# Scores of a cross-attention kernel: the place of the seventh Strassen product among its neighbours

## The chip, the cores and the metric

One core of a Trainium2 chip runs the kernel. The metric is the device time of one execution in microseconds (us), the median of the runs shown. Engines are called by their names: TensorE (PE in the profile, its weight loads PEld), VectorE (DVE), ScalarE (ACT), GpSimd (POOL) and SyncE, which issues the DMAs (SPq).

## What is computed

The reference is one gated cross-attention layer on 4 batches of 1024 rows of width 1024, with 2048 context rows of width 512:

```python
memory_proj = jnp.einsum('bme,de->bmd', memory, W_mem)
scores = jnp.einsum('bnd,bmd->bnm', hidden_states, memory_proj) / jnp.sqrt(jnp.float32(D))
attn = jax.nn.softmax(scores, axis=-1)
memory_context = jnp.einsum('bnm,bmd->bnd', attn, memory_proj)
gate_input = jnp.concatenate([hidden_states, memory_context], axis=-1)
gate = jax.nn.sigmoid(jnp.einsum('bnf,df->bnd', gate_input, W_gate) + b_gate)
fused = hidden_states + gate * memory_context
return _rmsnorm(fused, norm_w)
```

## The kernel before

The kernel never forms the projected memory. It multiplies the rows by W_mem first (Q, width 512), and the scores are then Q times the raw context. Every fp32 product is made of three passes of fp32r operands: an operand is split into a high part (a cast on ScalarE) and a low part (a subtraction on VectorE or GpSimd), and high x high, high x low and low x high are added up in PSUM.

Four stages follow one another: Q; a part of the gate; per batch the scores and then the products of the probabilities with the context; and the rest of the gate with the output. The change lies in the scores.

The scores of a batch are worked in two halves of 1024 context columns (h = 0 and 1), and each half in four pairs of units of 128 rows (k = 0 to 3). So there are 8 pairs per batch and 32 in all; this document numbers them G = 8b + 4h + k, from pair 0 to pair 31. The 256 x 1024 scores of a pair are made by a Strassen-Winograd scheme of seven products, numbered 1 to 7. Each is one call of `strassen` (L2034 to L2041), which is two contraction tiles by three passes, six matmuls of 128 x 512.

A pair has four PSUM banks, and the pairs alternate between banks 0 to 3 and 4 to 7 (`s_bank[k % 2]`; the profile's "banks0" and "banks1" are double banks of the one, "banks2" and "banks3" of the other). Where each product goes, and what stands between the products on the other engines, is this:

- Product 1 opens the first bank. ScalarE copies it into the third (`seed_b`, L1022, signal `copy_b`), so that product 4 may add to it there.
- Product 2 opens the fourth bank. ScalarE keeps a copy of it in SBUF (`keep_22`, L1035, signal `copy_22`).
- Product 3 is added to the first bank, and so must wait for `copy_b`. ScalarE then keeps a copy of that bank (`keep_12`, L1042, signal `copy_12`).
- Product 4 goes to the third bank, product 6 to the fourth (it waits for `copy_22`), product 5 to the first (it waits for `copy_12`).
- After product 6 VectorE adds the kept copy (`close_0`: L1566), takes the row maximum (L1551) and scales it (L1556 or L1559). ScalarE then makes the exponentials of unit 0 (`exps(k, 0)`, L1047, for h = 1 with a small one, L1052, behind).
- After product 5 VectorE adds the other kept copy into the second bank (`add_last`: L1576, signal `add_22`). Product 7 is added to the first bank after that. It belongs to the pair before: `scores` issues it within the next pair, and `close_1` (L1551 again) and `exps(k - 1, 1)` on ScalarE finish unit 1.

Each engine runs its instructions in the order in which they are written. On ScalarE a pair is: `seed_b`, `keep_22`, `fill(0)`, `keep_12`, `exps` of unit 1 of the pair before, `fill(1)`, `exps` of unit 0. On VectorE it is: `add_last` of the pair before, `fill(0)`, `close_1` of the pair before, `fill(1)`, `close_0`. The fills are work for coming pairs: high parts on ScalarE (L981, L1006, L1013), transposes (L1510) and low parts (L390) on VectorE. GpSimd makes sums and low parts of the left operands (L784 to L795). SyncE stores the exponentials (L573) and loads the raw context (L535).

Products 1 and 2 also wait for the exponentials of the pair two before (`exp_done`), whose banks they overwrite; with `L2037` is meant the matmul line of all seven products.

Of the kernel before, what the change touches and what calls it, by code (L numbers as in the profile page):

```python
# [20 lines left out]
def build(nc, x, mem, w_mem, w_gate, b_gate, norm_w, out):  # L21
# [28 lines left out]
    with ExitStack() as ctx:  # L50
# [139 lines left out]
        def w_region(H):  # L190
            return (H // 2 + H % 2) % 2
# [22 lines left out]
        def gemm(b, h, k):  # L214
            return GPB * b + PPB * h + k
# [4 lines left out]
        def left_of(b, h, k):  # L220
            if h == 0:
                return LPB * b + k
            return LPB * b + (pair_of(b, h, k) if k < 2 else k + 2)
# [17 lines left out]
        def left_operand(L, i):  # L241
            k = {A11: 0, A12: 1, S1: 0, S3: 1, S2: 2, S4: 3, A22: 0}[i]
            return left_group(L, 1 if i in (A11, A12) else 3 if i == A22 else 2)[:, :, CB * k:CB * (k + 1)]
# [1696 lines left out]
        def _(pe):  # L1940
# [93 lines left out]
            def strassen(ps, x, w, opens, closes, signal):  # L2034
                for t in range(CH):
                    for m, (a, b) in enumerate(PASSES):
                        mm = nc.tensor.matmul(ps, x[:, a, P * t:P * (t + 1)], w[:, b, t, :],  # L2037
                                              start=opens and t == 0 and m == 0,
                                              stop=closes and t == CH - 1 and m == len(PASSES) - 1,
                                              skip_group_check=True)  # L2040
                mm.then_inc(signal, 1)  # L2041

            def score_product(b, h, k, n):
                G, H, L = gemm(b, h, k), 2 * b + h, left_of(b, h, k)
                ca_bank, _, cb_bank, cf_bank = s_bank[k % 2]
                if k == 0:
                    pe.wait_ge(mt_ready, NPROD * H + n)
                if n in (1, 2, 7) and (h == 0 or k >= 2):
                    pe.wait_ge(uq_ready, 3 * L + {1: 1, 2: 2, 7: 3}[n])
                if n == 1:  # L2050
                    if b == 0 and h == 0 and k == 0:
                        pe.wait_ge(z_ev, (NPAIR - 1) * NEV + EV_S3)
                    elif h == 0 and k < 2:
                        if b > 0:
                            pe.wait_ge(am_ready, UPB * b - 1 + k)
                    else:
                        pe.wait_ge(exp_done[1], G - 1)
                if n == 2:
                    if b == 0 and h == 0 and k == 0:
                        pe.wait_ge(z_ev, NPAIR * NEV)  # L2060
                    elif h == 0 and k < 2:
                        if b > 0 and k == 0:
                            pe.wait_ge(pt_ready, UPB * b * MB)
                    else:
                        pe.wait_ge(exp_done[0], G - 1)
                if n == 3:
                    pe.wait_ge(copy_b, G + 1)
                if n == 6:
                    pe.wait_ge(copy_22, G + 1)
                if n == 5:  # L2070
                    pe.wait_ge(copy_12, G + 1)
                if n == 7:
                    pe.wait_ge(add_22, G + 1)
                ps = {1: ca_bank, 2: cf_bank, 3: ca_bank, 4: cb_bank, 5: ca_bank, 6: cf_bank, 7: ca_bank}[n]
                strassen(ps, left_operand(L, ORDER[n - 1]), c_w[w_region(H)][n - 1], n in (1, 2), n in (4, 6, 7),
                         s_prod[n])

            def scores(b, h, k):
                score_product(b, h, k, 1)
                score_product(b, h, k, 2)  # L2080
                if k:
                    score_product(b, h, k - 1, 7)
                elif h:
                    score_product(b, 0, PPB - 1, 7)
                for n in (3, 4, 6, 5):
                    score_product(b, h, k, n)

            def with_memory(b, i, g):
# [14 lines left out]
            for b in range(NB):  # L2103
                for h in range(2):
                    for k in range(PPB):
                        scores(b, h, k)
                for i in range(UPB):
                    for g in range(MB):
                        with_memory(b, i, g)
                        if i == 0 and g == 0:  # L2110
                            score_product(b, 1, PPB - 1, 7)
# [86 lines left out]
```

## Time and profile before

| | before |
|---|---|
| device time, median of 3 runs | 1512.55 us (1512.15 to 1512.95) |
| device time of the profiled execution | 1512.55 us |
| span of the profiled execution | 1510.7 us |
| matmuls | 6528, busy 1485.5 us |
| granted TensorE clock, mean | 0.998 |
| VectorE busy | 1180.4 us |
| ScalarE busy | 660.9 us |

The span runs from the first to the last instruction of the trace, and the device time is 1.85 us longer. A row of the timeline gives the start in us from the span's beginning, the duration, the engine, the line, and in brackets the idle time of the engine before it and what ended it. Rows of one form that follow one another are merged (x12 is twelve instructions). Weight loads run beside the matmuls, and a product's first weight load marks its start.

### The profile page before, as it was taken

To read this page: it belongs to the slowest core of one execution; us is meant where nothing else is said; L and a number is where in the kernel's file an instruction comes from. 1 tells how busy PE (TensorE), PEld (TensorE's weight loads), DVE (VectorE), ACT (ScalarE), POOL (GpSimd) and SP (SyncE) were. 2 spreads that over 40 slices of the span, in tenths; PEclk is the share of its full clock that TensorE was granted. 3 is DMA by queue.
4 is the path that set the end of the run, shared out by engine and by line. 5 is a ranking of instruction groups with operands and counts; after the bars stand their busy time and mean duration, and the time that the engine had idled before them with its cause. 6 is when DMAs were issued, how large, how long until landed. Compare 5 with 4: busy or idle time off the path is not lost.

```text
span 1510.7 us, 20134 instructions
## 1 busy us (share of the span) xinstructions
PE 1485.5 (98%) x6528; PEld 1224.9 (81%) x6528; DVE 1180.4 (78%) x1552; ACT 660.9 (44%) x1025; POOL 305.7 (20%) x262
## 2 busy tenths in 40 slices
PE   7999999999999989999999999999999999999997
PEld 6888888888888868888888888888888788888885
DVE  6555768777777888886778767886778989899997
ACT  4333332222222258444764277436744454444443
POOL 0000000000000295115532273207520011111111
PEclk9999999999999999999999999999999999999999
DMA  9999535333333369983699359972888445454542
GB/s 187 220 232 232 128 100 161 111 110 109 109 109 105 101 158 258 237 191 93 197 263 208 94 154 262 216 168 98 248 239 184 152 181 195 191 192 191 191 192 112
DMA packets 231181, 259.81 MB, mean 172 GB/s; under 512 B 34768, under 2 KB 178128, under 8 KB 230864
## 3 DMA queue, kind: packets, MB, share of 16 engines
q1 hardware_dynamic: 231120, 259.06, 61.5%
q8 instruction: 30, 0.49, 0.1%
q14 instruction: 31, 0.25, 0.1%
HBM read 170.92 MB, written 85.98 MB: 170 GB/s over the span
## 4 chain that ended last, share of the span: by engine, by line
PE 91%; DVE 3%; POOL 3%; DMA 1%; issue 1%; ACT 1%; SPq 1%; DVEq 0%; POOLq 0%; ACTq 0%
PE banks L1944 36%; PE banks L2117 20%; PE banks L1991 19%; PE banks L2037 16%; DMA prob_scratch<-prob 1%; POOL region_l L795 1%; DVE region_n L390 0%; DVE region_t L390 0%; DVE neg_max L1551 0%; POOL region_f L775 0%; POOL region_f L785 0%; POOL region_f L784 0%; SPq L347 0%; ACT prob L1047 0%; DVE region_f L1529 0%
## 5 line engine op out<-in xcount | busy, mean ns | idle before, releaser
L1944 PE MATMUL banks<-region_t,region_n 128*128 128x512 f32 x960 | 219.7, 391 | 8.3 <-DVE region_n L390 7.2
L1944 PEld LDWEIGHTS banks<-region_t,region_n 128*128 128x128 f32 x960 | 181.0, 189 | 46.5 <-DVE region_t L390 8.7
L775 POOL TENSOR_TENSOR region_f<-region_f 128x1024 f32<-128x1024 f32 x22 | 58.0, 2643 | 712.1 <-DVE region_f L1510 620.1
L390 DVE TENSOR_TENSOR region_t<-region_f,region_t 128x1024 fp32r<-128x1024 f32 (+2 forms) x95 | 142.1, 1514 | 65.4 <-ACT region_t L874 56.2
L1944 PE MATMUL banks<-region_n,region_l 128*128 128x512 f32 x768 | 174.7, 389 | 0.0
L1944 PE MATMUL banks<-region_t,region_l 128*128 128x512 f32 x768 | 174.7, 389 | 0.0
L1944 PEld LDWEIGHTS banks<-region_n,region_l 128*128 128x128 f32 x768 | 144.1, 188 | 29.9
L1944 PEld LDWEIGHTS banks<-region_t,region_l 128*128 128x128 f32 x768 | 144.1, 188 | 29.9
L1077 ACT CAST region_l<-banks 128x512 fp32r<-128x512 f32 x128 | 75.0, 586 | 171.7 <-PE banks L1944 85.3
L1991 PE MATMUL banks<-region_t,region_l 128*128 128x512 f32 x576 | 135.8, 389 | 0.0
L1991 PEld LDWEIGHTS banks<-region_t,region_l 128*128 128x128 f32 x576 | 108.1, 188 | 22.5
L2117 PE MATMUL banks<-region_t,region_l 128*128 128x512 f32 x480 | 120.6, 389 | 0.2 <-DVE region_l L390 0.2
L2117 PE MATMUL banks<-region_n,region_l 128*128 128x512 f32 x480 | 120.5, 389 | 0.0
L2037 PE MATMUL banks<-region_t,region_l 128*128 128x512 f32 x480 | 115.0, 391 | 4.4 <-POOL region_l L795 2.4
L939 ACT CAST region_l<-region_f 128x512 fp32r<-128x512 f32 x80 | 49.5, 623 | 158.7 <-PE banks L1991 146.5
L2037 PE MATMUL banks<-region_n,region_l 128*128 128x512 f32 x480 | 114.0, 390 | 0.4 <-DVE banks L1576 0.3
L390 DVE TENSOR_TENSOR region_l<-banks,region_l 128x512 fp32r<-128x512 f32 x128 | 86.5, 681 | 34.1 <-ACT region_l L1077 31.5
L2037 PEld LDWEIGHTS banks<-region_t,region_l 128*128 128x128 f32 x480 | 89.5, 188 | 25.3 <-issue 4.1
L390 DVE TENSOR_TENSOR region_n<-region_f,region_n 128x1024 fp32r<-128x1024 f32 (+3 forms) x102 | 102.7, 1026 | 5.2 <-ACT region_n L1013 2.8
L2037 PEld LDWEIGHTS banks<-region_n,region_l 128*128 128x128 f32 x480 | 89.9, 188 | 20.0 <-issue 1.4
L2117 PEld LDWEIGHTS banks<-region_t,region_l 128*128 128x128 f32 x480 | 90.0, 188 | 19.3 <-issue 0.6
L2117 PEld LDWEIGHTS banks<-region_n,region_l 128*128 128x128 f32 x480 | 90.0, 188 | 19.1 <-DVE region_f L1712 0.4
(126 smaller groups left out, 2393.4 us busy)
## 6 DMA issues: line engine op xcount, KB each, us to landing
region_f<-in_ctx SPq DMA_DIRECT2D x128, 256.0 KB, 5.6
region_f<-prob_scratch SPq DMA_DIRECT2D x160, 128.0 KB, 4.6
region_f<-in_x SPq DMA_DIRECT2D x64, 256.0 KB, 5.7
region_f<-in_x SPq DMA_DIRECT2D x128, 128.0 KB, 2.7
prob_scratch<-prob SPq DMA_DIRECT2D x32, 512.0 KB, 4.9
prob_scratch<-region_f SPq DMA_DIRECT2D x32, 512.0 KB, 3.7
region_f<-in_x SPq DMA_DIRECT2D x16, 1024.0 KB, 4.9
out<-region_f SPq DMA_DIRECT2D x31, 512.0 KB, 2.7
```

What stands on the lines that cost most here:

```text
L390: return nc.vector.tensor_tensor(dst, src, hi.bitcast(F32), ALU.subtract)
L775: nc.gpsimd.tensor_tensor(dst, a, b, ALU.subtract).then_inc(mt_sum, 1)
L795: nc.gpsimd.tensor_tensor(v[:, LO], q_group(L, n), v[:, HI].bitcast(F32), ALU.subtract).then_inc(uq_ready, 1)
L939: nc.scalar.copy(z_x[i][:, HI], quarter(z_f[i])).then_inc(z_hi, 1)
L1077: nc.scalar.copy(b_pt(HI, g), ps_t[g % 2]).then_inc(pt_hi, 1)
L1944: mm = nc.tensor.matmul(dst, lhs(a), rhs(b), start=first and n == 0, stop=last and n == len(PASSES) - 1)
L1991: mm = nc.tensor.matmul(ps[:], z_x[i][:, a, t, :], z_w[i][:, b, t, :], start=opens and t == 0 and n == 0, stop=closes and t == HT - 1 and ...
L2037: mm = nc.tensor.matmul(ps, x[:, a, P * t:P * (t + 1)], w[:, b, t, :], start=opens and t == 0 and m == 0, stop=closes and t == CH - 1 and ...
L2117: mm = nc.tensor.matmul(ps[:], x[:, a, P * t:P * (t + 1)], w[n][:, b, t, :], start=opens and t == 0 and m == 0, stop=closes and t == CH - ...
```

## The change

In `scores`, product 7 of the pair ahead was issued between products 2 and 3 of the pair at hand. Now it is issued between products 3 and 4. Nothing else differs: no instruction is added or dropped, and no wait is added to or taken from any product.

```diff
             def scores(b, h, k):
                 score_product(b, h, k, 1)
                 score_product(b, h, k, 2)
+                score_product(b, h, k, 3)
                 if k:
                     score_product(b, h, k - 1, 7)
                 elif h:
                     score_product(b, 0, PPB - 1, 7)
-                for n in (3, 4, 6, 5):
+                for n in (4, 6, 5):
                     score_product(b, h, k, n)
```

The first pair of a batch has no product 7 of another pair in it, so 28 of the 32 pairs change. The last product 7 of a batch stands in the stage behind and does not move.

TensorE's order in pair 5 (second half of batch 0, k = 1), before. The products in order are 1, 2, 7 of pair 4, 3, 4, 6, 5, and the six matmuls of each are one or two rows:

```order
L2037 MATMUL banks2<-region_n,region_l 128x512 [waits exp_done1]
L2037 MATMUL banks2<-region_n,region_l 128x512 x5
L2037 MATMUL banks3<-region_n 128x512 [waits exp_done0]
L2037 MATMUL banks3<-region_n 128x512 x5
L2037 MATMUL banks0<-region_n,region_l 128x512 [waits add_22,mt_ready]
L2037 MATMUL banks0<-region_n,region_l 128x512 x5
L2037 MATMUL banks2<-region_n 128x512 [waits copy_b]
L2037 MATMUL banks2<-region_n 128x512 x5
L2037 MATMUL banks3<-region_n,region_l 128x512 x6
L2037 MATMUL banks3<-region_n 128x512 [waits copy_22]
```

The same place after the change:

```order
L2037 MATMUL banks2<-region_n,region_l 128x512 [waits exp_done1]
L2037 MATMUL banks2<-region_n,region_l 128x512 x5
L2037 MATMUL banks3<-region_n 128x512 [waits exp_done0]
L2037 MATMUL banks3<-region_n 128x512 x5
L2037 MATMUL banks2<-region_n 128x512 [waits copy_b]
L2037 MATMUL banks2<-region_n 128x512 x5
L2037 MATMUL banks0<-region_n,region_l 128x512 [waits add_22,mt_ready]
L2037 MATMUL banks0<-region_n,region_l 128x512 x5
L2037 MATMUL banks3<-region_n,region_l 128x512 x6
L2037 MATMUL banks3<-region_n 128x512 [waits copy_22]
```

The product on banks2 that waits for `copy_b` (product 3) now stands directly behind product 2, and the one on banks0 that waits for `add_22` (product 7 of pair 4) behind it.

ScalarE's order is the same before and after. In pair 6 it starts with the exponentials of pair 5's unit 0 and the copy that product 3 of pair 6 waits for:

```order
L1047 ACTIVATE prob,half_sum<-banks0,neg_max 128x1024 [waits neg_ready1]
L1052 ACTIVATE weight<-neg_max 128x1
L1006 CAST region_l<-region_f 128x256 [waits s_prod7]
L1013 CAST region_t<-region_f 128x2048 [waits s_prod6,s_prod5,mn_loaded2]
L1047 ACTIVATE region_f,half_sum<-banks3,neg_max 128x1024 [waits neg_ready0]
L1052 ACTIVATE weight<-neg_max 128x1
L1022 COPY banks1<-banks0 128x512 [waits s_prod1]
L1035 COPY prob<-banks1 128x512 [waits p_stored01,s_prod2]
```

The first row works on the result of product 7 of pair 4, the fifth on that of product 6 of pair 5, and the copy of L1022 stands behind both; none of these rows moved.

## Rows read from the trace of the kernel before

**Rows 1.** The page: TensorE's busy time, and the chain that ended last.

```profile
PE 1485.5 (98%) x6528; PEld 1224.9 (81%) x6528; DVE 1180.4 (78%) x1552; ACT 660.9 (44%) x1025; POOL 305.7 (20%) x262
PE 91%; DVE 3%; POOL 3%; DMA 1%; issue 1%; ACT 1%; SPq 1%; DVEq 0%; POOLq 0%; ACTq 0%
```

**Rows 2.** Windows of the scores: busy us (count) by engine, PEclk, DMA share, GB/s.

```profile
540.00:615.00 75.00, 72.55 (x315) 58.30 (x314) 60.98 (x69) 52.57 (x83) 46.59 (x35) 1.00 0.82 226
...
1030.00:1108.00 78.00, 78.00 (x346) 64.55 (x345) 53.98 (x66) 55.90 (x90) 42.97 (x33) 1.00 0.71 205
```

**Rows 3.** TensorE's waits, 533 to 1110 us: us in total, times, longest.

```profile
PE banks L2037 <- POOL region_l L795: 2.4, 2, 1.7
PE banks L2037 <- ACT prob L1042: 1.0, 1, 1.0
...
PE banks L2037 <- DVE banks L1576: 0.5, 2, 0.3
```

**Rows 4.** Timeline, 584 to 599 us: pair 5 and the start of pair 6.

```profile
588.38 1.22 PEld L2037 LDWEIGHTS banks<-region_n,region_l 128*128 128x128 f32 x6 [0.54 <-issue]
...
588.99 0.58 ACT L1022 COPY banks<-banks 128x512 f32<-128x512 f32 x1
...
589.64 1.34 PEld L2037 LDWEIGHTS banks<-region_n 128*128 128x128 f32 x6
...
591.93 1.12 ACT L1047 ACTIVATE prob<-banks,neg_max 128x1024 f32<-128x1024 f32 x1
592.39 2.68 PEld L2037 LDWEIGHTS banks<-region_n 128*128 128x128 f32 x12
...
593.51 1.92 ACT L1013 CAST region_t<-region_f 128x2048 fp32r<-128x2048 f32 x1
...
594.17 0.70 DVE L1566 TENSOR_TENSOR banks<-banks,region_f 128x512 f32<-128x512 f32 x1 [1.12 <-PE banks L2037]
...
595.11 4.04 PEld L2037 LDWEIGHTS banks<-region_n,region_l 128*128 128x128 f32 x18
...
596.41 1.12 ACT L1047 ACTIVATE region_f<-banks,neg_max 128x1024 f32<-128x1024 f32 x1 [0.98 <-DVE neg_max L1556]
...
597.71 0.58 ACT L1022 COPY banks<-banks 128x512 f32<-128x512 f32 x1
```

**Rows 5.** Timeline, 724 to 736 us: pair 10 from its product 3 on.

```profile
724.31 1.32 PEld L2037 LDWEIGHTS banks<-region_n,region_t 128*128 128x128 f32 x6
...
724.73 1.23 DVE L1551 TENSOR_REDUCE neg_max<-banks 128x1 f32<-128x1024 f32 x1 [1.35 <-PE banks L2037]
724.75 5.34 POOL L795 TENSOR_TENSOR region_l<-region_f,region_l 128x512 fp32r<-128x512 f32 x3
...
726.06 3.43 DVE L390 TENSOR_TENSOR region_t<-region_f,region_t 128x1024 fp32r<-128x1024 f32 x1
...
726.57 1.12 ACT L1047 ACTIVATE region_f<-banks,neg_max 128x1024 f32<-128x1024 f32 x1
...
727.97 2.01 ACT L981 CAST region_t<-region_f 128x1024 fp32r<-128x1024 f32 x2
729.41 0.69 DVE L1566 TENSOR_TENSOR banks<-banks,prob 128x512 f32<-128x512 f32 x1
...
731.58 1.12 ACT L1047 ACTIVATE prob<-banks,neg_max 128x1024 f32<-128x1024 f32 x1 [1.60 <-DVE neg_max L1559]
...
732.68 0.59 ACT L1022 COPY banks<-banks 128x512 f32<-128x512 f32 x1
```

**Rows 6.** Timeline, 738 to 756 us: pair 12, first of the second half of batch 1.

```profile
744.41 0.59 ACT L1035 COPY prob<-banks 128x512 f32<-128x512 f32 x1 [2.20 <-DMA prob_scratch<-prob]
...
746.83 2.36 DVE L390 TENSOR_TENSOR region_n<-region_f,region_n 128x1024 fp32r<-128x1024 f32 x2 [1.65 <-ACT region_n L1013]
```

**Rows 7.** Timeline, 560 to 600 us: places in pairs 2, 3 and 4 of batch 0.

```profile
561.10 2.89 DVE L1529 TENSOR_TENSOR region_f<-region_f 128x1024 f32<-128x1024 f32 x2
...
564.53 2.62 PEld L2037 LDWEIGHTS banks<-region_t,region_l 128*128 128x128 f32 x12 [1.38 <-ACT prob L1042]
...
573.57 2.94 ACT L981 CAST region_n<-region_f 128x1024 fp32r<-128x1024 f32 x3
...
581.51 1.21 DVE L390 TENSOR_TENSOR region_n<-region_f,region_n 128x1024 fp32r<-128x1024 f32 x1
...
582.65 2.90 DVE L390 TENSOR_TENSOR region_t<-region_f,region_t 128x1024 fp32r<-128x1024 f32 x2
```

## The prediction, before the result was known

> **What bounds the kernel now.** I read the page first. TensorE is busy for 98% of the span and carries 91% of the chain that ended last [rows 1], so the kernel goes at TensorE's pace. A reordering that adds no work can then win only idle time of TensorE, and loses whatever wait it opens. The windows say how much idle time the scores hold: 2.4 us in the stretch of batch 0, and none that shows in the 78 us of batch 3 [rows 2]. The waits tell whose they are: GpSimd's low parts and one copy of ScalarE in the ramp of batch 0, which the order of 3 and 7 does not touch, and 0.5 us behind the add L1576, which product 7 waits for [rows 3]. By the idle time before its weight loads product 7 waits in five pairs, 0.5, 0.5, 0.2, 0.6 and 0.1 us, together 1.9 us (the first of them is the 0.54 in [rows 4]). That is all there is to win.
>
> **The grid.** The weight loads of products 6 and 5 start at 592.39 and those of the next product 1 at 595.11 [rows 4]: 1.36 us per product. From one product 3 to the next are seven products, 9.52 us, and 28 of the 32 pairs have a product 7 of their neighbour in them. What matters is how late each release is against this grid, so I look at what stands on ScalarE and VectorE between the two moved products and the copy that product 3 waits for.
>
> **What product 3 gives up (the direct term).** It moves one product, 1.36 us, nearer to product 1, and its release is the copy L1022. That copy is not released by product 1 but by ScalarE's own order: it stands behind the exponentials of unit 0, and those hang on product 6 of the pair before. From product 6's weight loads at 592.39 it is 1.78 us to the add (594.17), 2.24 to the exponentials (596.41), 1.30 to the copy (597.71) [rows 4], and 0.65 from a copy's start to product 3's loads (588.99 to 589.64, where they follow at once). Sum 5.97 us. Between 6 and 3 stood five products (6, 5, 1, 2, 7: 6.80 us) and now stand four (5.44 us). The spare of 0.83 becomes a stall of 0.53 us. In the first half of a batch the small exponential is missing: 1.78 + 2.17 + 1.10 [rows 5] + 0.65 = 5.70, a stall of 0.26 us. So every pair pays at least that.
>
> **What product 7 brings with it (the fill terms).** It moves 1.36 us later, and two lists stand between it and the same copy. From product 7 to the next product 3 there will be six products (7, 4, 6, 5, 1, 2), 8.16 us, where there were eight, 10.88.
> - On ScalarE: exponentials of unit 1 start 3.62 us behind product 7 (722.95, that is 1.36 before the 724.31 of product 3, to 726.57). They and the fill last 3.41 us (to 729.98), then the exponentials of unit 0 and the copy, 1.10, and the release, 0.65 [rows 5]. Sum 8.78, a stall of 0.62. In a second half they and the fill last 3.50 (591.93 to 595.43, [rows 4]), and 1.30 stands for 1.10: 9.07, a stall of 0.91.
> - On VectorE: 1.78 us to the maximum, 1.33 to the fill's start, the fill, 2.17 or 2.24 from the add to the exponentials, then as above. A fill of one plain subtraction (1.2 to 1.6 us) stays below ScalarE's list. A longer one decides.
>
> The stall is the largest of the three terms, and since the whole chain turns with the pair, each pair pays its own again.
>
> **Pair by pair, batches 1 to 3**, which look alike to 0.1 us in nearly all rows. Pair 9 (of 8 to 15) 0.26, since no product 7 stands in pair 8; pair 10: 0.62; pair 12: 0.26 (the fills of pair 11 are short); pairs 14 and 15: 0.91 each. Two are uncertain:
> - Pair 11. The fill before it holds a subtraction of 3.43 us, beside GpSimd's three of 5.34 us together [rows 5]. If it keeps that length the sum is 1.78 + 1.33 + 3.43 + 2.17 + 1.75 = 10.46, a stall of 2.3; if it gets its plain length, 0.62. GpSimd's list hangs on ScalarE's casts behind the copy and moves with the copy, by 0.6 us, while the subtraction moves by 2.3, so most of the overlap goes. I take 0.9. The Trainium skill (SBUF — State Buffer, section "SBUF: two separate sides") says that VectorE and GpSimd hold a shared pair of ports for a whole instruction and the second one waits. By that rule the subtraction would end one plain length behind GpSimd's wide one, which also comes to 0.9; by a fixed 3.43 the three batches would cost 4 us more.
> - Pair 13. Two subtractions, 2.36 us [rows 6]: 1.78 + 1.33 + 2.36 + 2.24 + 1.95 = 9.66, a stall of 1.5. They start on ScalarE's cast, which stands behind a copy (L1035) that waits 2.20 us for the store of pair 10's second exponentials [rows 6], and these come later too now. If the landing moves by all of that, the stall is 3.0; if the fill hides, 0.91. The loads ahead of that store set its landing as much as its issue does, so I take 1.5.
>
> Sum: 0.26 + 0.62 + 0.9 + 0.26 + 1.5 + 0.91 + 0.91 = 5.4 us a batch, 16.1 for three.
>
> **Batch 0** has heavier fills. Pair 2's stall falls ahead of product 5's wait of 1.38 us [rows 7], which GpSimd's sums set: 0.1 remains. Pair 3: the fill is 2.89 us on VectorE, 9.92 in all, a stall of 1.8, less what product 2's own wait in pair 3 hides: 1.4. Pair 4: three casts, 2.94 us on ScalarE [rows 7], so 1.1 + 2.94 = 4.04 in place of 3.41: 9.41, a stall of 1.3. Pair 5: three subtractions, 581.51 to 585.55 [rows 7]: 1.78 + 1.33 + 4.04 + 2.24 + 1.95 = 11.34, a stall of 3.1 (2.6 with plain lengths). Pairs 6 and 7: 0.9 each. Sum 7.7 us.
>
> **What comes back.** Product 7's waits go, since it has 1.36 us more: 1.9 us. After a wait the next product follows 1.26 us later, not 1.36 (588.38 to 589.64, [rows 4]): 0.1 for each of 26 stalls, 2.6 us. TensorE has almost no idle time behind the scores to absorb the rest. No DMA, and none of GpSimd's or SyncE's instructions, is added or reordered.
>
> Sum: 16.1 + 7.7 - 1.9 - 2.6 = 19.3 us. The profiled execution took 1512.55 us, 1.85 more than its span, and is the median itself, so the forecast is 1512.55 + 19.3 = 1531.9, given as 1532.
>
> **Rivals.**
> - Only the direct term: the fills give way, as ScalarE's and VectorE's other work moves forward into the stalls. For it speaks that both are idle for a quarter of the stretch and more [rows 2]; against it, that both work in written order, and the fill stands behind product 7's result. Four times 0.26 and three times 0.53, less 0.7, is 1.9 us a batch, 5.8 for three; 1.7 in batch 0; less 1.9: 5.6 us, 1518. Chance 0.12.
> - The heavy case: the long subtraction keeps 3.43 us (+1.4) and the late store holds ScalarE up in full (+1.5), in three batches: +8.7, 1541. Chance 0.18.
> - Not slower: the waits that follow within a pair absorb the stalls, as product 5's does in pair 2, and product 7's 1.9 us are won: 1510.6. It decides if behind each stall stands a wait at least as long. The trace shows one such in 28 pairs, and batch 3 has no idle time in its window. Chance 0.04.
> - The stalls are not there at all because ScalarE's copy comes earlier than its row of before: nothing ahead of it got shorter, so this is within the chance above. The order shows that the change does what it says.
>
> **Numbers.** Forecast 0.66, heavy 0.18, direct only 0.12, not slower 0.04. The forecast's own bounds (pairs 3, 5, 11 and 13 at their ends) are 1527 to 1537; the range takes in most of the heavy case and the direct one: 1520 to 1541. A difference under 0.2%, 3 us, can't be told from none here. Slower 0.95, same 0.03, faster 0.02.
>
> **What would show it.** In the profile after, product 3's weight loads have idle time before them in 26 or 27 pairs, released by L1022: 0.2 to 0.3 us in pairs 9 and 12, 0.9 in 14 and 15, 3 in pair 5. Product 7's loads have none. The maximum behind product 7 waits for TensorE, and the add L1566 of pairs with long fills follows the fill without idle time. The four windows of the scores grow by about 7, 4.5, 4 and 5 us, and the rest of the span by nothing. I am wrong if product 3 shows no idle time, if the growth lies in the products with the context, or if TensorE's granted clock falls in the scores.

## The result and the profile after

| | before | after |
|---|---|---|
| device time, median of 3 runs | 1512.55 us | 1534.7 us (1532.35 to 1534.71) |
| ratio, 95% interval | | 1.0137 (1.0124 to 1.0151) |
| span of the profiled execution | 1510.7 us | 1532.9 us |
| TensorE busy | 1485.5 us | 1495.0 us |
| granted TensorE clock, mean | 0.998 | 0.996 |
| GpSimd busy | 305.7 us | 292.3 us |

The new order costs 22.15 us, 1.4%. The forecast was 1532, 19.4 us more than before.

The page after, for the two lines of [rows 1]:

```profile
PE 1495.0 (98%) x6528; PEld 1225.5 (80%) x6528; DVE 1176.0 (77%) x1552; ACT 661.5 (43%) x1025; POOL 292.3 (19%) x262
...
PE 85%; DVE 6%; ACT 3%; issue 2%; POOL 2%; DMA 1%; SPq 1%; DVEq 0%; POOLq 0%; ACTq 0%
```

The instructions are the same, and TensorE still seems 98% busy. The chain tells more: VectorE's share went from 3% to 6% and ScalarE's from 1% to 3%. Work that ran beside TensorE is now waited for.

TensorE's waits from 533 to 1130 us after, as [rows 3] (us in total, times, longest):

```profile
PE banks L2037 <- ACT banks L1022: 10.9, 9, 3.2
PE banks L2037 <- POOL region_l L795: 3.1, 3, 1.7
PE banks L2037 <- DVE region_n L390: 1.4, 1, 1.4
PE banks L2037 <- issue: 0.9, 1, 0.9
PE banks L2037 <- POOL region_n L795: 0.7, 1, 0.7
```

The copy L1022, which is not in [rows 3] at all, heads the list, and product 7's waits on L1576 are gone. The third line is product 3 of pair 4. The view names the event that came last, but the low part which that product needs was done by 581.52, and its weight loads (585.42) follow the start of the copy (584.72) by 0.70 us, so that wait ended with the copy too. The view counts waits of the matmuls and leaves out the short ones. The idle time before the weight loads is the better measure. This is the timeline of pairs 9 and 10 after, the first half of batch 1:

```profile
723.41 1.12 ACT L1047 ACTIVATE prob<-banks,neg_max 128x1024 f32<-128x1024 f32 x1 [1.21 <-DVE neg_max L1559]
...
724.52 0.59 ACT L1022 COPY banks<-banks 128x512 f32<-128x512 f32 x1
...
725.16 8.03 PEld L2037 LDWEIGHTS banks<-region_n,region_l 128*128 128x128 f32 x36 [0.31 <-ACT banks L1022]
...
728.21 1.23 DVE L1551 TENSOR_REDUCE neg_max<-banks 128x1 f32<-128x1024 f32 x1 [2.56 <-PE banks L2037]
728.27 2.42 POOL L795 TENSOR_TENSOR region_t<-region_f,region_t 128x1024 fp32r<-128x1024 f32 x1
...
729.54 2.23 DVE L390 TENSOR_TENSOR region_t<-region_f,region_t 128x1024 fp32r<-128x1024 f32 x1
729.66 1.12 ACT L1047 ACTIVATE prob<-banks,neg_max 128x1024 f32<-128x1024 f32 x1 [1.02 <-DVE neg_max L1559]
...
731.70 0.69 DVE L1566 TENSOR_TENSOR banks<-banks,region_f 128x512 f32<-128x512 f32 x1
...
733.86 1.12 ACT L1047 ACTIVATE region_f<-banks,neg_max 128x1024 f32<-128x1024 f32 x1 [0.81 <-DVE neg_max L1559]
...
734.97 0.59 ACT L1022 COPY banks<-banks 128x512 f32<-128x512 f32 x1
...
735.61 0.53 PEld L2037 LDWEIGHTS banks<-region_n,region_t 128*128 128x128 f32 x3 [1.06 <-ACT banks L1022]
```

Product 3 of pair 9 starts at 725.16, 0.64 us behind the start of the copy, and that of pair 10 at 735.61, again 0.64 behind its copy. The copy follows the exponentials of unit 0 by 1.11. In pair 9 these come straight from product 6 of pair 8. In pair 10 the add L1566 (731.70) follows the fill's subtraction without idle time. It is the chain that the prediction followed.

An idle time of 0.04 us stands before each product in both traces. Less that, the idle time before product 3's weight loads is, pair by pair:

| pair | priced | after | pair | priced | batch 1 | batch 2 | batch 3 |
|---|---|---|---|---|---|---|---|
| 2 | 0.1 left over | 0.2 | 9 (17, 25) | 0.26 | 0.27 | 0.27 | 0.27 |
| 3 | 1.4 | 3.6 | 10 | 0.62 | 1.0 | 1.0 | 1.0 |
| 4 | 1.3 | 1.7 | 11 | 0.9 | 0.27 | 0.27 | 0.27 |
| 5 | 3.1 | 2.5 | 12 | 0.26 | 0.33 | 0.33 | 0.33 |
| 6 | 0.9 | 0.5 | 13 | 1.5 | 1.4 | 1.9 | 1.4 |
| 7 | 0.9 | 0.5 | 14, 15 | 0.91 each | 0.5 each | 0.6, 0.5 | 0.5 each |
| sum | 7.7 | 9.0 | sum | 5.4 | 4.3 | 4.9 | 4.3 |

Pair 1 is the only one of 28 without a stall. Product 1 of the first pair of batches 1, 2 and 3 starts 11.5, 14.8 and 18.5 us later than before, and the span ends 22.2 us later. So batch 0 gives 11.3 us and the others 3.3, 3.7 and 3.7. All of it lies in the scores: from the last product 7 of a batch to product 1 of the next it is 85.7 us in both traces, and behind the last one 403.1 us in both.

One wait outside the table moved as well. In pair 2, product 2 waits 1.1 us for GpSimd's low parts, where it waited 0.2, and product 5 waits 0.3 where it waited 1.3. The two nearly cancel.

Batch 0 lost more than its stalls. The waits of 3.64 and 2.56 us in pairs 3 and 5, with the fill ahead of pair 4 between them:

```profile
563.40 5.39 DVE L1529 TENSOR_TENSOR region_f<-region_f 128x1024 f32<-128x1024 f32 x2
...
564.31 3.40 POOL L795 TENSOR_TENSOR region_n<-region_f,region_n 128x1024 fp32r<-128x1024 f32 x1
...
568.71 0.69 DVE L1566 TENSOR_TENSOR banks<-banks,prob 128x512 f32<-128x512 f32 x1
...
572.63 1.41 PEld L2037 LDWEIGHTS banks<-region_t,region_n 128*128 128x128 f32 x6 [3.64 <-ACT banks L1022]
...
574.13 4.08 PEld L2037 LDWEIGHTS banks<-region_t,region_l 128*128 128x128 f32 x12
...
578.25 2.68 PEld L2037 LDWEIGHTS banks<-region_t,region_n 128*128 128x128 f32 x12
...
578.62 2.90 DVE L390 TENSOR_TENSOR region_n<-region_f,region_n 128x1024 fp32r<-128x1024 f32 x2
...
585.42 1.23 PEld L2037 LDWEIGHTS banks<-region_n,region_l 128*128 128x128 f32 x6 [1.77 <-DVE region_n L390]
...
597.38 2.10 PEld L2037 LDWEIGHTS banks<-region_n 128*128 128x128 f32 x6 [2.56 <-ACT banks L1022]
...
599.58 3.37 PEld L2037 LDWEIGHTS banks<-region_n,region_l 128*128 128x128 f32 x12
...
602.03 1.22 DVE L1551 TENSOR_REDUCE neg_max<-banks 128x1 f32<-128x1024 f32 x1 [4.88 <-PE banks L2037]
602.99 2.68 PEld L2037 LDWEIGHTS banks<-region_n 128*128 128x128 f32 x12
...
603.54 1.12 ACT L1047 ACTIVATE prob<-banks,neg_max 128x1024 f32<-128x1024 f32 x1 [2.71 <-DVE neg_max L1556]
```

Windows of TensorE there (length, busy, granted clock, DMA share, GB/s):

```profile
572.00:576.00 4.00, 3.37 (x10) 0.70 0.82 243
576.00:584.00 8.00, 8.00 (x34) 0.93 0.42 138
...
596.00:598.00 2.00, 0.62 (x2) 0.88 0.96 281
598.00:600.00 2.00, 2.00 (x6) 0.50 1.00 329
600.00:602.00 2.00, 2.00 (x8) 0.77 0.46 163
602.00:606.00 4.00, 4.00 (x19) 1.00 0.11 44
```

Behind both waits the granted clock fell to its lower level, 1.2 GHz (0.50), for some microseconds. The product after the first wait took 1.50 us (572.63 to 574.13) and the next two 4.12 in place of 2.72; after the second it was 2.20 and 3.41. Against the usual 1.26 and 2.72 us this is 1.6 us each time, 3.3 us together. These slow matmuls are a third of the 9.5 us by which TensorE's busy time grew. The rest is not work either. The rows of the matmuls ahead of a wait run on about 0.4 us into it: ahead of product 3 of pair 3 the weight loads show 3.64 us of idle time and the matmuls 3.21, and the stalls of 0.3 and 0.5 us do not show in the matmuls' rows at all. Between the two traces the idle time ahead of the products of the scores grew by 20.7 us in the weight loads' rows and by 12.4 in the matmuls'.

### The profile page after: what moved, and what is told of

The parts are those of the page before. It is cut to its first block, busy times and chain, and to the rows that moved or that the text cites. A ratio compares the mean times of both kernels' runs of the same rounds, so it can differ in the third digit from the quotient of the medians.

```text
span 1532.9 us, 20134 instructions
## 1 busy us (share of the span) xinstructions
PE 1495.0 (98%) x6528; PEld 1225.5 (80%) x6528; DVE 1176.0 (77%) x1552; ACT 661.5 (43%) x1025; POOL 292.3 (19%) x262
## 4 chain that ended last, share of the span: by engine, by line
PE 85%; DVE 6%; ACT 3%; issue 2%; POOL 2%; DMA 1%; SPq 1%; DVEq 0%; POOLq 0%; ACTq 0%
PE banks L1944 36%; PE banks L2118 19%; PE banks L1991 19%; PE banks L2037 11%; DVE neg_max L1551 2%; DVE region_n L390 1%; POOL region_l L795 1%; DVE region_t L390 1%; ACT banks L1022 1%; ACT prob L1047 0%; ACT region_t L1013 0%; ACT region_n L1013 0%; DVE banks L1566 0%; DMA prob_scratch<-prob 0%; ACT region_f L1047 0%
## 5 line engine op out<-in xcount | busy, mean ns | idle before, releaser
L390 DVE TENSOR_TENSOR region_t<-region_f,region_t 128x1024 fp32r<-128x1024 f32 (+2 forms) x95 | 138.8, 1479 | 64.8 <-ACT region_t L874 57.0
L1944 PEld LDWEIGHTS banks<-region_n,region_l 128*128 128x128 f32 x768 | 144.2, 188 | 29.9
L1551 DVE TENSOR_REDUCE neg_max<-banks 128x1 f32<-128x1024 f32 x64 | 78.0, 1219 | 71.3 <-PE banks L2037 70.2
```

What stands on the lines that cost most here:

```text
L390: return nc.vector.tensor_tensor(dst, src, hi.bitcast(F32), ALU.subtract)
L1551: nc.vector.reduce_max(neg_max[:, col:col + 1], bank_pair[2 * (k % 2) + 1 - u][:], AX_X).then_inc(max_done[u], 1)
L1944: mm = nc.tensor.matmul(dst, lhs(a), rhs(b), start=first and n == 0, stop=last and n == len(PASSES) - 1)
```

## The experiments

The theory: product 3 waits for a copy that stands on ScalarE behind the exponentials of unit 0, and those hang on product 6 of the pair before; a fill on VectorE that follows product 7 makes them later still. The rivals: product 7's later place is what costs, through the banks that products 1 and 2 wait for; TensorE dislikes the new neighbours; the loads and stores have shifted. The runs were made on several chips, so each is told against the kernel before on its own chip.

| run | median us | before, same chip | difference | ratio, 95% interval |
|---|---|---|---|---|
| changed kernel | 1534.7 | 1512.55 | +22.2 | 1.0137 (1.0124 to 1.0151) |
| 1 new order in batch 0 | 1524.56 | 1513.4 | +11.2 | 1.0075 (1.0059 to 1.0092) |
| 2 new order in batches 1 to 3 | 1523.12 | 1513.4 | +9.7 | 1.0065 (1.0048 to 1.0081) |
| 3 new order, copy early | 1514.93 | 1513.4 | +1.5 | 1.0008 (0.9998 to 1.0017) |
| 4 old order, added copy | 1514.07 | 1513.4 | +0.7 | 1.0006 (0.9997 to 1.0016) |
| 5 new order, added copy | 1543.23 | 1513.33 | +29.9 | 1.0194 (1.0177 to 1.0211) |
| 6 new order, fill behind | 1527.93 | 1513.33 | +14.6 | 1.0097 (1.008 to 1.0114) |
| 7 new order but in pairs 3, 5 | 1528.98 | 1513.33 | +15.7 | 1.0107 (1.0092 to 1.0124) |
| 8 old order, copy early | 1515.15 | 1513.33 | +1.8 | 1.0012 (1.0002 to 1.0021) |
| 9 as 6, last pair spared | 1520.97 | 1513.79 | +7.2 | 1.0047 (1.0032 to 1.0062) |
| 10 new order, 3 and 9 | 1516.07 | 1513.79 | +2.3 | 1.0015 (1.0006 to 1.0024) |
| 11 old order, 3 and 9 | 1530.08 | 1513.79 | +16.3 | 1.0106 (1.0091 to 1.0122) |

### Where: batch 0, or the others

```diff
             def scores(b, h, k):
                 score_product(b, h, k, 1)
                 score_product(b, h, k, 2)
-                score_product(b, h, k, 3)
+                late = b == 0
+                if late:
+                    score_product(b, h, k, 3)
...
-                for n in (4, 6, 5):
+                for n in (4, 6, 5) if late else (3, 4, 6, 5):
```

> The new order in batch 0 alone, the old one in batches 1 to 3. In the two traces the start of batch 1 stands 11.3 us later after the change, and the rest of the loss, 10.9 us, comes in batches 1 to 3. My theory (each pair pays its own stalls, and nothing is given back or added later) expects 1512.5 + 11.3 = 1523.9 us, or about 2 us less if TensorE's granted clock does not fall in the two longest stalls. The rival, that a delay in one stage is made good or made worse in the next (loads and stores shift against the work), expects another sum than 22.2 us over this run and the next.

The second run has `late = b > 0`.

> The old order in batch 0, the new one in batches 1 to 3. My theory expects 1512.5 + 10.9 = 1523.4 us, with the granted clock at 1.00 in all of the scores, since no stall here is longer than 2 us. The rival of shifting loads expects a sum over this run and the one before that is not 22.2 us.

They gave +11.2 and +9.7, together 20.9 of 22.2 us, which their intervals hold. In the first, product 3 stalls nearly as in the changed kernel (3.6, 1.4, 2.5, 0.5, 0.5 us in pairs 3 to 7) and no product 3 waits behind batch 0. The second has the stalls of the table in batches 1 to 3, but for 1.4 us in place of 1.9 in pair 21, and a clock of 0.998. Each pair pays its own; nothing is made good in a later stage.

### What product 3 waits for

```diff
             def scores_act(b, h, k, fill):
-                seed_b(b, h, k)
+                if h == 0 and k == 0:
+                    seed_b(b, h, k)
...
                 fill(1)
+                if k < PPB - 1:
+                    seed_b(b, h, k + 1)
+                elif h == 0:
+                    seed_b(b, 1, 0)
                 exps(b, h, k, 0)
```

> The changed kernel, but on ScalarE the copy that product 3 waits for stands ahead of the exponentials of unit 0 of the pair before, not behind them. Theory 1 (product 3 waits because the copy stands behind those exponentials): the copy starts 1.78 us behind product 1, ends 0.6 later, and product 3 finds it done; the stalls of 0.3 to 3.6 us go, product 7's old waits of 1.9 us stay away, and the time is 1510 to 1513 us. Theory 2 (product 7's later place delays the exponentials and with them the banks that products 1 and 2 wait for, so that the stalls move to those): 1518 to 1530 us, with idle time ahead of products 1 and 2. Theory 3 (products 2 and 3 at consecutive places cost TensorE something of its own): no change from 1534.

It gave +1.5, so 20.6 of the 22.2 us went with the place of one copy on ScalarE. The time, 1514.9 us, is 2 us above the range of theory 1 and far below those of the other two. This is TensorE's list of waits in that run (five lines were added, so the matmuls are L2042 and the add L1581):

```profile
PE banks L2042 <- POOL region_l L795: 3.1, 3, 1.7
...
PE banks L2042 <- issue: 0.9, 1, 0.9
PE banks L2042 <- DVE banks L1581: 0.8, 1, 0.8
PE banks L2042 <- POOL region_n L795: 0.7, 1, 0.7
```

L1022 is not in it. Product 3 has 0.05 us of idle time in one pair and none in the others. What is left is 1.2 us at product 7 in pair 3, 0.6 at product 5 of pairs 20 and 28, and product 2's wait of 1.1 us in pair 2, most of which product 5 of that pair gains back. Product 7's later place, theory 2, is worth no more than these, and of a cost of the neighbours themselves, theory 3, nothing shows.

The same edit on the kernel before:

> The kernel before with ScalarE's copy ahead of the exponentials of unit 0, as in the third experiment, but with the old order on TensorE. Product 3 does not wait there (0.07 us or more of room in every pair), so the earlier copy wins nothing, and product 7's waits on VectorE, 1.9 us in five pairs, stay: 1512 to 1513 us. If it is slower, the exponentials behind the copy came too late for products 1 and 2 or for the stores.

It gave +1.8 where I expected about none, and its interval is clear of none. The copy wins nothing there, as forecast. Waits of 0.6 to 1.0 us stand before product 5 of pairs 12, 20 and 28, where there was one of 0.2, product 2 of pair 3 waits 1.3 in place of 0.4, and product 7's waits stay.

### The same cost on both orders

```diff
+                act.wait_ge(padded, gemm(b, h, k))
+                nc.scalar.copy(pad[:], s_bank[k % 2][0][:, 0:384]).then_inc(padded, 1)
                 nc.scalar.copy(s_cb, s_bank[k % 2][0]).then_inc(copy_b, 1)
```

> The kernel before, with one more copy on ScalarE (128 x 384, about 0.45 us, into a buffer that nobody reads) ahead of each copy that product 3 waits for. Between that copy's end and product 3 the trace of before has 0.9 to 1.15 us in most pairs and under 0.15 us in four. My theory expects those to hide it but for the four and the pairs near them: 1513 to 1516 us. If the copies of ScalarE bound the old order as well, it is 0.45 us x 28, 1525 us.

> The changed kernel with the same added copy on ScalarE. My theory: product 3 now starts 0.05 us behind the copy in 24 of 28 pairs, so nearly all of the added 0.45 us is paid in each: 11 to 13 us more than the changed kernel, 1544 to 1548 us. If TensorE's wait were set by VectorE's fill or by product 7 alone, a copy on ScalarE would partly hide: under 1540 us.

The added copy takes 0.47 us and moves the next one by 0.36. With the old order that cost +0.7, not told from none, and with the new one 7.7 us more than the changed kernel has (29.9 less 22.2). I had 11 to 13, since I took 0.45 for what each pair pays. It is 0.37: product 3's idle time in pairs 9, 11, 12, 14 and 15 is 0.64, 0.64, 0.70, 0.88 and 0.88, each 0.37 more than in the changed kernel. Two stalls did not grow. Pair 10 has 0.95 in place of 1.02: there the added copy moved VectorE's subtraction and GpSimd's apart, and the subtraction took 1.80 us in place of 2.23. Pair 5 has 2.5 in both; why is open. All of product 3's stalls together are 30.8 us, 8.3 more than in the changed kernel. The time, 1543.2, is just under my range, and not all of it is the copy's: in this run's trace the clock falls three times in batch 0, not twice (more on this below). This is the profile of pair 14 in that run, in which the copy is L1026:

```profile
779.54 1.12 ACT L1051 ACTIVATE region_f<-banks,neg_max 128x1024 f32<-128x1024 f32 x1
...
780.84 0.46 ACT L1025 COPY pad<-banks 128x384 f32<-128x384 f32 x1
781.20 0.59 ACT L1026 COPY banks<-banks 128x512 f32<-128x512 f32 x1
...
781.84 8.05 PEld L2041 LDWEIGHTS banks<-region_t,region_l 128*128 128x128 f32 x36 [0.92 <-ACT banks L1026]
```

### The fill on VectorE

```diff
                     close_1(*before)
-                fill(1)
                 close_0(b, h, k)
+                fill(1)
                 fill(2)
```

> The changed kernel, but on VectorE the second fill of a pair stands behind the closing of unit 0, not ahead of it. Theory: in the pairs whose add L1566 follows the fill at once (with long subtractions or sums) the stall falls to the direct term, 0.3 in first halves and 0.5 in second halves: pair 3 from 3.6, pair 4 from 1.8, pair 5 from 2.6, pairs 10, 13 and their like from 1.1 and 1.4. The granted clock stays at 1.00. That is some 5 us less in batch 0 with the clock, 1.7 us less in each other batch: 1524 to 1527 us. If the fill only moves its delay to the maximum of unit 1 of the pair (product 7's exponentials, which product 1 waits for), stalls appear at product 1 and the time stays above 1530.

Behind batch 0 the stalls fell as expected: 0.27, 0.27, 0.27, 0.33, 0.51, 0.51, 0.52 us in pairs 9 to 15, the size of the direct term, and the clock stayed at 1.00. In batch 0 pair 3 has 0.05, but pair 4 still 1.2: there three casts of ScalarE, 2.95 us, stand ahead of the exponentials, which is the prediction's other fill term. The time is +14.6, 1 us over my range, since batches 1 to 3 had won nothing. Their gain is in a line which the changed kernel has not:

```profile
PE banks L1944 <- DVE region_n L390: 7.2, 1, 7.2
PE banks L1944 <- DVE region_l L390: 6.2, 4, 1.5
```

The first line is the kernel's start. The second is the first product with the context, once in each batch: in the last pair the fill is the low part of the first transposed probabilities, and it had become late. So the ninth run leaves that pair alone:

```diff
+                last = h == 1 and k == PPB - 1
+                if last:
+                    fill(1)
                 close_0(b, h, k)
-                fill(1)
+                if not last:
+                    fill(1)
```

> The sixth kernel (the changed order, VectorE's second fill behind the closing of unit 0), but in the last pair of a batch the fill stays ahead, since the first product with the context waits for it; that wait of 1.5 us in each batch ate what the shorter stalls won. Theory: the wait goes, the stalls at product 3 stay at 0.3 and 0.5 us: 1527.9 less 4 x 1.5, about 1522 us. What is left over the kernel before is then the direct term alone, which the prediction priced at 5.6 us and which the stalls of the sixth kernel make 2.0 us a batch, less product 7's old waits. If the 1.5 us come back elsewhere, 1527.

It gave +7.2; the wait is gone, and product 3's stalls are 2.7, 3.0 and 2.7 us in batches 1 to 3. This is nearly the rival "only the direct term" made real: 7.2 us measured, 5.6 priced. In batch 0 it is not pure, since pair 4 keeps its 1.2 us and product 7 waits 1.3 us in pairs 3 and 5. The fills of VectorE and what they brought with them (the longer stalls, the clock) are the rest: 15 us by the table, 13.4 between the two profiled runs (1534.71 and 1521.27 us).

### The clock

In the changed kernel `late` is false for pairs 3 and 5 only.

> The changed kernel with the old order in pairs 3 and 5 of batch 0 alone, the two whose product 3 waited longest (3.64 and 2.56 us) and behind whose waits the granted clock fell to half. Theory: the clock stays at 1.00, and with the stalls (about 2.3 and 2.5 us more than the old order's) about 3.2 us of slow matmuls go too: 1534.7 less 6 to 8, so 1527 to 1529 us. If the slow matmuls had nothing to do with the stalls, only the stalls go and the clock still falls somewhere in batch 0: 1530 us.

It gave +15.7, 6.5 less than the changed kernel, as expected, at a clock of 1.00 in all windows of batch 0. But the parts of the 6.5 were not as expected. The slow matmuls are gone. Of the stalls only 4.0 us went, and not in the places I named: with the old order in pairs 3 and 5 it is product 7 that waits there, 2.6 and 1.3 us, while product 3 of pair 4 waits 0.3 in place of 1.7. This is pair 3:

```profile
567.45 1.23 PEld L2037 LDWEIGHTS banks<-region_t,region_n 128*128 128x128 f32 x6 [0.42 <-POOL region_n L795]
571.28 1.23 PEld L2037 LDWEIGHTS banks<-region_t,region_l 128*128 128x128 f32 x6 [2.60 <-issue]
572.54 1.32 PEld L2037 LDWEIGHTS banks<-region_t,region_n 128*128 128x128 f32 x6
```

That is 2.60 us of idle time with no fall of the clock behind it, where 2.56 us in the changed kernel had one. In the fifth run there is one behind 2.32 us, at product 3 of pair 4:

```profile
587.21 1.22 PEld L2041 LDWEIGHTS banks<-region_n,region_l 128*128 128x128 f32 x6 [2.32 <-DVE region_n L392]
...
588.00:592.00 4.00, 4.00 (x12) 0.58 0.30 116
```

The length of a wait alone does not decide it.

### Is there a version that beats both

Both moves together, on the new order and on the old one:

> The changed order with both: ScalarE's copy ahead of the exponentials of unit 0, VectorE's second fill behind the closing of unit 0 but in the last pair. Theory: no stall at product 3 and none of the 1.2 us at product 7 in pair 3 that the early copy alone had; GpSimd's waits in the ramp of batch 0 stay. 1 to 3 us less than the early copy alone (1514.9), so 1512 to 1514, and no more than 2 us under the kernel before, for TensorE has no more idle time to give.

> The order of before with the same two moves on ScalarE and VectorE. Product 7's waits (1.9 us) stood behind long fills on VectorE, which are out of its way now, so they should go here too: 1511.5 to 1513.5 us, the same as the new order with both. If the new order itself is worth something once its stalls are gone, it is the faster of the two by more than 0.5 us; if product 7 is too early for VectorE in this order whatever stands ahead, this one keeps waits at product 7.

The new order with both gave +2.3, no better than the early copy alone and 2 us above my range. Product 7 waits in pairs 3, 4 and 5 now (0.4, 0.9, 1.3 us). The old order with both gave +16.3, against my 1511.5 to 1513.5. TensorE's waits there:

```profile
PE banks L2046 <- DVE banks L1581: 12.0, 15, 2.3
```

A fill behind the closing of unit 0 stands ahead of the add that product 7 waits for. In the old order product 7 stands only two products behind product 5, and it waited in 24 pairs: 8.1 us in batch 0, 4.2 to 4.4 in each other. In the new order it has three products, and the same fills leave 2.6 us in batch 0 and under 0.4 in the others. So the later place of product 7 is worth 14 us in that arrangement, in which the old order's trace also has one fall of the clock, behind a wait of 2.71 us. It is worth 1.9 us in the kernel before, where the fills stand ahead of the closing. None of the twelve kernels is faster than the one before.

## Why the prediction came out as it did

The path was right: product 3 waits for ScalarE's copy, in 27 pairs, and all the time lost lies in the scores. Several sizes were wrong, in both directions. Two readings of the list below rest on these rows. Before, pair 5:

```profile
590.08 1.23 DVE L1551 TENSOR_REDUCE neg_max<-banks 128x1 f32<-128x1024 f32 x1 [0.69 <-PE banks L2037]
...
591.45 0.59 ACT L1042 COPY region_f<-banks 128x512 f32<-128x512 f32 x1
```

After, the end of pair 13, ahead of the copy that product 3 of pair 14 waits for:

```profile
772.05 1.91 ACT L1013 CAST region_n<-region_f 128x2048 fp32r<-128x2048 f32 x1
...
773.67 0.21 DVE L1556 TENSOR_SCALAR neg_max<-neg_max 128x1 f32<-128x1 f32 x1
...
773.92 1.12 ACT L1047 ACTIVATE region_f<-banks,neg_max 128x1024 f32<-128x1024 f32 x1
```

- **TensorE's pace sets the time, 1.9 us to win, every stall paid in full.** Right: product 7's waits went, and the sum over the two parts of the kernel holds.
- **The direct term, 0.26 and 0.53 us.** Right to 0.02 us where it decides: 0.27 in pairs 9 and 11 and 0.51 in 14 and 15. Pair 12 has 0.33.
- **ScalarE's fill term, 0.62 and 0.91.** This step was wrong in size. I read 3.62 us from product 7 to its exponentials in [rows 5]. In the old order these stood behind ScalarE's copy L1042, which product 3, one product behind, released. In the new order that copy is early, and the exponentials follow the start of the maximum by 1.51 us (602.03 to 603.54) where they did by 1.85 before (590.08 to 591.93). That takes 0.34 us off the term and leaves 0.28 in pair 10 and 0.57 in second halves, nearly level with the direct term. The rows of pair 13 show the tie: the cast ends at 773.96 and the scaling of the maximum at 773.88, and the exponentials start at 773.92. The stalls of pairs 6, 7, 14 and 15 and their like are 0.5 us, so in eight pairs I had 0.4 us each too much, 3.2 us. Where ScalarE has three casts the term is real: 1.2 us in pair 4 of the sixth and ninth runs, priced at 1.3.
- **Pair 11, 0.9 us, from the long subtraction.** It had 0.27, and pair 10 had 1.0 in place of 0.62. The two engines met one pair earlier: the subtraction of 2.23 us started at 729.54, and GpSimd's wide one (728.27, 2.42 us) ended at 730.69. The subtraction ended 1.1 us behind that, about its plain length. By the rule of the Trainium skill (SBUF — State Buffer, section "SBUF: two separate sides"), that the second of the two waits for the first one's whole instruction, the trace agrees. What I had wrong was which pair they meet in.
- **Pair 13, 1.5 us.** It had 1.4, 1.9 and 1.4. The late store that I named as the danger is the 1.9: in batch 2 ScalarE's copy L1035 waited 2.63 us for it, in batch 1 1.34.
- **Batch 0.** Pair 3 was the mis-sized term: 3.6 us for 1.4. I took VectorE's two sums at the 2.89 us of [rows 7]; they took 5.39, beside GpSimd's low part of 3.40. In the sixth run, where they start at 566.96, behind the end of that low part (564.34, 2.41 us), they took 2.84. I had allowed for such meetings in pair 11 and not here. Pair 4 had 1.7 for 1.3, and by another list: VectorE's two subtractions took 2.90 us (578.62 to 581.52, in my formula a stall of 1.8), and the add L1566 followed at 581.44, while ScalarE's casts, which I had priced, were done 0.83 us before the exponentials. Pair 5 had 2.5 for 3.1, the 2.6 with plain lengths: its three subtractions ended 3.5 us after their start and not 4.04.
- **The ramp of batch 0, which the order of 3 and 7 does not touch.** It does. The low parts that product 2 of pair 2 waits for follow casts of ScalarE, and these stand behind the exponentials of a product 7: GpSimd starts on them at 555.14, and at 554.01 before. It cost nothing only because product 5 of the same pair got back as much.
- **Both engines idle for a quarter of the stretch and more [rows 2].** VectorE is busy for 60.98 of 75 us in batch 0, so it is idle for 19%. This was said for a rival and is in no sum.
- **The granted clock.** I charged nothing and named its fall as a sign that I am wrong, and it fell, behind the two longest waits: 3.3 us. With it and pair 3 batch 0 cost 11.3 us; by my terms, less what I let come back, it was 6.7. Batches 1 to 3 cost 10.7, where I had 12.6. The two errors partly cancel. That 1532 is so near to 1534.7 is luck to that extent.

## What to carry to other kernels

Before a product is moved nearer to what it needs, follow its release back through the issuing engine's own order: here the copy's input was ready 1.78 us behind product 1, but the copy stood behind work that hung on a product of the pair before. A slack read from the old order holds only for that order, so look at each wait on the path and ask whether the moved instruction is the one that set it. And price an overlap of VectorE and GpSimd subtractions from both ends everywhere, since it moves with everything else.

## What was not expected of the hardware

- The granted clock fell to 0.50 behind waits of 2.32 us (fifth run) and 2.56 us (changed kernel) and not behind one of 2.60 us (seventh run). What decides it is left open. The third run of the changed kernel had 1532.35 us at a mean clock of 0.997 where the others had 1534.7 at 0.996, which would fit one slow stretch less; no trace of that run was taken.
- VectorE's two sums of 128 x 1024 took 2.89 us in the kernel before and 5.39 in the changed one. GpSimd's low part beside them grew too, to 3.40 us from the 2.41 that it takes in the sixth run, so the meeting lengthened both.
